# Coarse queries and keys as pair sums of the projected fine ones, on GpSimd

## The chip, the cores and the metric

The kernel runs on one core of a Trainium2 chip. The metric is the time of one execution in microseconds on the device. Engines: TensorE (PE; its weight loads are listed apart as PEld), VectorE (DVE), ScalarE (ACT), GpSimd (POOL), SyncE (SP, which here only issues DMAs).

## The reference, cut to what matters

Four sequences of 512 tokens and width 128 go through two layers: an attention of 16 heads and a gated feed-forward part, then a hierarchical attention, and then a block with a small causal attention and a mixture of eight experts. The change lies in the hierarchical attention, and an edge of it in the two causal ones.

```python
qkv = x @ w_qkv.T                         # 16 heads of 64
q = split_heads(q) * DIM_HEAD ** (-0.5)
qkvs = [(q, k, v)]
for _ in range(num_levels):               # 4 coarse levels here
    q = q.reshape(q.shape[0], -1, 2, DIM_HEAD).mean(2)
    k = k.reshape(k.shape[0], -1, 2, DIM_HEAD).mean(2)
    v = v.reshape(v.shape[0], -1, 2, DIM_HEAD).sum(2)
    qkvs.append((q, k, v))
for lvl, (ql, kl, vl) in enumerate(qkvs):
    # blocks of 16; level 0: the block itself, causal
    # levels 1 to 4: queries of the odd block against keys of the even block of each pair
    S = jnp.einsum('bnid,bnjd->bnij', q2, k1b)
    A = jnp.exp(S - S.max(-1, keepdims=True))
    y = jnp.einsum('bnij,bnjd->bnid', A, v1b)
out = Ysum / (Asum + EPS)[..., None]
```

So a coarse query is the mean of 2, 4, 8 or 16 fine queries. The projection is linear, so one may average first and project then, or project first and average then.

## The kernel before

**Batches and sections.** The four sequences are four batches, one after the other. Each has a `head` (layer 0 and the norms), a `rest` (the hierarchical attention, and then the causal attention of layer 1 with the first maxima of it mixed in), and a `junction` with the next batch. The experts of one batch run beside the head of the next. Every engine has its own instruction list, in an order written out by hand; `product_plan` gives each product its place in PSUM and counts fills and drains of places.

**The hierarchical attention** (`rest`). 16 heads go in G = 4 groups of 4. A group g has three units u = 3g, 3g+1 and 3g+2. A unit works on two tiles of 128 rows: the first two units on the four fine tiles, the third on the two tiles of coarse rows (level 1, and levels 2 to 4 together). For a unit TensorE makes the scores in `hscores` (L1740, 64 matmuls of 32x32 tiles), VectorE adds a mask (`extract`, L1368) and takes the maxima (L1374), GpSimd subtracts them (L787), VectorE transposes (`flip`, L1391), ScalarE takes the exponentials (L1000, L1011), and TensorE weighs the values two units later (`hweigh`, L1774). In `rest` of PE, a unit with u % 3 == 0 weighs before it makes its scores.

**Projections.** `pieces_at(u)` lists the projections that stand in a unit behind its scores: in unit 3g the first piece of values and the four pieces of coarse queries and keys of group g, `("hqk", g, cc, side, 1)`; in unit 3g+1 the two other pieces of values and the first of the four fine pieces of group g+1; in unit 3g+2 the other three. All use one PSUM place with two banks in turn, which ScalarE empties in `take` (L979 for queries and keys, L986 for values). ScalarE's order within a unit is: the first piece, the exponentials of the sums (L1000, waits for GpSimd's subtraction), the second piece, two quarters of the weights (L1011), the third piece, two quarters, the rest of the pieces.

**Coarse rows.** In `head`, GpSimd makes pair sums of the normalised input `xn1T` (L760) and from them three operands of 256 columns in `coarse` (L772): odd blocks scaled by halves for the queries, even blocks scaled for the keys, even blocks unscaled for the values. TensorE projects each group's coarse queries and keys from them (L1714 with `coarse`, 256 columns), and the coarse values (L1720 with `coarse`).

**Maxima of layer 1.** 32 steps of the causal attention's first pass (L1444 and L1447 on PE, L1189 on DVE, banks 4 and 5 in turn) are mixed into units 5 to 12, four to a unit: two before VectorE's `extract` and two behind its `flip`.

**Values' operand.** `v_aug` holds the values of the causal attentions, 32 columns for each head, of which 8 or 4 are values and the others 1; it is the stationary operand in `weigh` (L1478).

Of the kernel before, what the change touches and what calls it, by code (L numbers as in the profile page):

```python
# [120 lines left out]
def pieces_at(u):  # L121


    g, r = u // 3, u % 3
    own = [("hqk", g, cc, side, 1) for cc in range(2) for side in range(2)]
    ahead = projections(g + 1) if g + 1 < G else []
    values = [("hv", g, tp) for tp in range(XT // 2)]
    return (values[:1] + own, values[1:] + ahead[:1], ahead[1:])[r]


def projections(g):


    return [("hqk", g, cc, side, 0) for cc in range(2) for side in range(2)]

# [278 lines left out]
def build(nc, dram, out):  # L414
    ctx = ExitStack()
    with ctx:
# [6 lines left out]
        def sem(name, per_batch=0, prime=False):  # L423
# [47 lines left out]

        coarse = sb("coarse", [P, 3, 2 * P])
        qT = [sb("qT", [P, 2, XT * P])]
        kT = [sb("kT", [P, 2, XT * P])]
        v_h = sb("v_h", [P, 2, XT, GH * HDH])
# [15 lines left out]

        probs_flat = probs[:, :, :, :].rearrange("p a r n -> p (a r) n")
        qT.append(probs_flat[:, 0:3, :].rearrange("p a (h n) -> p (a h) n", h=2).rearrange(
            "p (two k) n -> p two (k n)", two=2))
        kT.append(rot[:, 0:3, :].rearrange("p a (h n) -> p (a h) n", h=2).rearrange(
            "p (two k) n -> p two (k n)", two=2))

# [43 lines left out]
        base_done = sem("base_done", 1)  # L541
        coarse_done = sem("coarse_done", COARSE_STEPS)
        hmax_done = sem("hmax_done", UNITS)
        hsub_done = sem("hsub_done", UNITS)
# [168 lines left out]
        def _(pool):  # L713
# [3 lines left out]

            pool.memset(coarse[:, :, 2 * P - BLOCK:2 * P], 0.0).then_inc(setup_pool[0], 1)
            pool.memset(hidden[:, :, :], 0.0).then_inc(setup_pool[0], 1)
# [24 lines left out]
            def head(b, moe):  # L744
# [20 lines left out]
                for level in range(1, LEVELS + 1):  # L765
                    width = N >> level
                    halves = sums[:, at:at + width].rearrange("p (k two i) -> p k two i", two=2, i=BLOCK)
                    half = width // 2
                    for kind, (odd, power) in enumerate(((1, level), (0, level), (0, 0))):
                        scale = w["halves"][:, power:power + 1].unsqueeze(2)\  # L770
                            .to_broadcast([P, half // BLOCK, BLOCK])
                        pool.tensor_tensor(  # L772
                            coarse[:, kind, to:to + half].rearrange("p (k i) -> p k i", i=BLOCK),
                            halves[:, :, odd, :], scale, ALU.mult).then_inc(coarse_done[0], 1)
                    at, to = at + width, to + half

            def rest(b, after):

                pool.wait_ge(*nth(xn1_done, b, T))
                pool.wait_ge(*nth(out_done, b, 0))  # L780
                pool.tensor_tensor(x1[:, :, :], x_sb[:, :, :],
                                   w["b_out"][:, :].unsqueeze(1).to_broadcast([P, T, D]), ALU.add)\
                    .then_inc(base_done[0], 1)

                for u in range(UNITS):
# [30 lines left out]
        def _(act):  # L816
# [147 lines left out]
            def rest(b, after):  # L964

                def take(key):
# [9 lines left out]
                    if key[0] == "hqk":  # L976
                        _, _, cc, side, ext = key
                        n0, n = (0, N) if ext == 0 else (N, 2 * P)
                        act.activation((qT, kT)[side][g % 2][:, cc, n0:n0 + n], psum[:, bank(b, *key), 0:n],  # L979
                                       ACT.Copy).then_inc(*frees(b, *key))  # L980
                        return
# [128 lines left out]
        def _(dve):  # L1110
# [305 lines left out]
        def _(pe):  # L1416
# [53 lines left out]
            def weigh(b, a, g, i):  # L1470
# [232 lines left out]
            def rest(b, after):  # L1703

                def project(key):
                    k = product(b, *key)
                    g = key[1]
                    if key[0] == "hqk":
                        _, _, cc, side, ext = key
                        lhs = w["qkv"][:, side * H * HDH + (2 * g + cc) * P:][:, 0:P]  # L1710
                        if g == 0 and ext == 1:
                            pe.wait_ge(*nth(coarse_done, b, COARSE_STEPS))
                        rhs, n = (xn1T[:, :], N) if ext == 0 else (coarse[:, side, :], 2 * P)
                        pe.matmul(psum[:, k, 0:n], lhs, rhs, start=True, stop=True).then_inc(*ends(b, *key))  # L1714
                        return
                    for i in range(2):
                        t = 2 * key[2] + i
                        lhs = xn1T[:, t * P:(t + 1) * P] if t < T else \
                            coarse[:, 2, (t - T) * P:(t - T + 1) * P]
                        ins = pe.matmul(psum[:, k, i * GH * HDH:(i + 1) * GH * HDH], lhs,  # L1720
# [4 lines left out]
                def hscores(u):  # L1725

                    g, tp = u // 3, u % 3
                    k = product(b, "hs", u)
                    if tp != 1:

                        pe.wait_ge(*drain(b, "hqk", g, 1, 1, 0 if tp == 0 else 1))

                    pe.ldweights(ident_b[:, :], tile_position=(0, 0))
                    for m in range(GH):
                        i, c = divmod(m, 2)
                        for q in range(4):
                            at = (2 * tp + i) * P + 32 * q
                            for r in range(R):
                                rows = slice(64 * r, 64 * r + 64)
                                ins = pe.matmul(psum[32 * q:32 * q + 32, k + r, m * 32:(m + 1) * 32],  # L1740
                                                qT[g % 2][rows, c, at:at + 32], kT[g % 2][rows, c, at:at + 32],
                                                start=True, stop=True)
                    ins.then_inc(*ends(b, "hs", u))
# [69 lines left out]
STACK_DMAS = (2 * 6 * R + R, 2 * 6 * R + R + 2 * R)  # L1813
COARSE_STEPS = LEVELS * 4
ROUTE_SUB = T + 1
# [6 lines left out]
    "qk0": [P, 4, P], "v0": [P, P], "o0": [P, P], "rope0": [P, 2, N], "ident": [P, P],  # L1822
    "bo": [P, P], "neg_half": [P, T], "eps": [P, 2, T], "halves": [P, LEVELS + 1],
# [3 lines left out]
    "rope1": [P, 2, N], "band": [P, 2, 32], "scatter": [P, 2, N], "numbers": [P, EXPERTS],  # L1827
}
# [19 lines left out]
def constants():  # L1848
# [5 lines left out]
    c["eps"] = np.stack([np.full((P, T), e, np.float32) for e in (LN_EPS, RMS_EPS)], 1)  # L1854
    c["halves"] = np.tile((0.5 ** np.arange(LEVELS + 1)).astype(np.float32), (P, 1))
    row, col = (p % 32)[:, None], np.arange(32)[None, :]
    same = row // BLOCK == col // BLOCK
    c["band"] = np.stack([np.where(same & (col <= row), 0.0, NEG), np.where(same, 0.0, NEG)], 1).astype(np.float32)
    scatter = np.zeros((P, 2, N), np.float32)
# [57 lines left out]
```

## Time and profile before

| | |
|---|---|
| median of three runs | 1025.08 us (1024.88 to 1026.16) |
| the profiled execution, its own time | 1026.91 us |
| its span, first to last instruction | 1025.0 us |
| mean granted TensorE clock | 0.975 of full speed |
| PE busy | 911.8 us, 89% |
| DVE busy | 550.9 us, 54% |
| ACT busy | 486.9 us, 48% |
| POOL busy | 92.3 us, 9% |
| first hierarchical part (batch 1) | 124.3 to some 191 us |

How to read it: the span is what the trace covers, the time of the execution is 1.9 us more. Busy shares are means over the span; PE's are modelled ends of pipelined matmuls. An operation in single precision on PE shows as two records.

### The profile page before, as it was taken

What the parts mean: (1) busy time and instruction counts of PE and PEld (TensorE: products, weight loads), DVE (VectorE), ACT (ScalarE), POOL (GpSimd) and SP (SyncE); (2) the same over time, 40 slices, a digit from 0 to 9 for tenths busy, and PEclk for the clock granted to TensorE, in tenths of its full rate; (3) what the DMA queues carried; (4) which work ended last, traced back from release to release, by engine and by line L of the source; (5) the groups of instructions that cost most, each with busy time, mean ns of one, the idle gap of its engine ahead of it and who ended that gap; (6) DMA issues with size and microseconds to landing.
All of it is one profiled execution on the core that took longest, in us unless ns stands there. A gap on an engine that the chain in (4) does not pass through costs nothing.

```text
span 1025.0 us, 22897 instructions
## 1 busy us (share of the span) xinstructions
PE 911.8 (89%) x9381; PEld 561.6 (55%) x9496; DVE 550.9 (54%) x1517; ACT 486.9 (48%) x906; POOL 92.3 (9%) x167
## 2 busy tenths in 40 slices
PE   4488799899989999999999989999998989989797
PEld 2145366565554656656554656656454556656554
DVE  5472335665684535673686434664667253565243
ACT  1145277553236377643426457654414547655221
POOL 4000310000000211000000210100000031000000
PEclk9699699999999999999999999999999999999799
DMA  8300010001300020000400020000310011000000
GB/s 282 111 2 18 11 33 2 3 2 19 46 2 1 2 70 2 3 2 3 63 1 2 1 51 21 3 2 2 45 19 3 2 35 26 2 3 2 1 0 11
DMA packets 22743, 23.30 MB, mean 23 GB/s; under 512 B 5232, under 2 KB 21488, under 8 KB 22128
## 3 DMA queue, kind: packets, MB, share of 16 engines
q1 hardware_dynamic: 20192, 19.40, 8.2%
q10 hardware_dynamic: 2448, 2.43, 0.8%
q8 instruction: 75, 1.23, 0.5%
q14 instruction: 28, 0.23, 0.1%
HBM read 9.24 MB, written 1.05 MB: 10 GB/s over the span
## 4 chain that ended last, share of the span: by engine, by line
PE 72%; DVE 12%; ACT 8%; issue 4%; DMA 1%; ACTq 1%; POOL 1%; SPq 0%; DVEq 0%; POOLq 0%
PE psum L1568 10%; PE psum L1478 8%; PE psum L1714 6%; PE psum L1444 6%; DVE maxima L1189 5%; PE psum L1463 5%; PE psum L1774 4%; PE psum L1581 4%; PE psum L1720 4%; PE psum L1740 3%; PE psum L1517 3%; PE psum L1447 2%; PE psum L1466 2%; DVE wide L1287 2%; PE psum L1487 2%
## 5 line engine op out<-in xcount | busy, mean ns | idle before, releaser
L1189 DVE TENSOR_REDUCE maxima<-psum 128x1 f32<-128x128 f32 (+3 forms) x512 | 229.8, 484 | 111.5 <-PE psum L1447 110.3
L855 ACT ACTIVATE probs<-psum 128x1024 f32<-128x1024 f32 (+3 forms) x256 | 174.3, 705 | 166.1 <-PE psum L1466 166.1
L1444 PE MATMUL psum<-ks,qs 128*128 128x128 bf16 (+3 forms) x469 | 131.3, 301 | 26.6 <-DMA ks<-parts 11.2
L1568 PE MATMUL psum<-hT,w_w 128*128 128x512 f32 x256 | 125.4, 614 | 3.8 <-DVE wide L1287 3.4
L1447 PE MATMUL psum<-hidden,ident_b 128*128 128x128 bf16 x512 | 108.9, 221 | 8.4 <-DVE maxima L1189 6.5
L1463 PE MATMUL psum<-qs,ks 128*128 128x256 bf16 (+3 forms) x488 | 105.4, 297 | 9.7 <-DVE maxima L1189 3.6
L1444 PEld LDWEIGHTS psum<-ks,qs 128*128 128x128 bf16 x512 | 49.5, 98 | 111.0 <-DVE maxima L1189 73.2
L1478 PE MATMUL psum<-probs,v_aug 128*32 128x512 f32 (+3 forms) x1024 | 95.2, 444 | 0.0
L1011 ACT ACTIVATE a_bd<-sT 32x256 f32<-32x256 f32 x192 | 78.7, 410 | 2.5
L1581 PEld LDWEIGHTS psum<-w_w,wide 128*128 128x128 f32 x512 | 64.2, 192 | 23.7 <-issue 19.0
L1581 PE MATMUL psum<-w_w,wide 128*128 128x128 f32 x512 | 69.4, 279 | 3.5 <-issue 3.5
L1714 PE MATMUL psum<-xn1T,w_qkv 128*128 128x512 f32 x128 | 68.5, 643 | 3.9 <-DVE x L1103 3.9
L1466 PE MATMUL psum<-hidden,ident_b 128*128 128x128 bf16 x512 | 69.8, 220 | 0.2 <-issue 0.2
L1568 PEld LDWEIGHTS psum<-hT,w_w 128*128 128x128 f32 x256 | 44.5, 194 | 45.1 <-issue 32.8
L1466 PEld LDWEIGHTS psum<-hidden,ident_b 128*128 128x128 bf16 x512 | 47.6, 98 | 25.5 <-issue 1.1
L1447 PEld LDWEIGHTS psum<-hidden,ident_b 128*128 128x128 bf16 x512 | 50.8, 99 | 18.3 <-issue 13.9
L1774 PE MATMUL psum<-a_bd,v_h 128*64 128x128 f32 (+3 forms) x1024 | 58.6, 256 | 0.0
L1774 PEld LDWEIGHTS psum<-a_bd,v_h 128*64 128x64 f32 x1024 | 49.5, 137 | 12.5 <-issue 7.0
L1463 PEld LDWEIGHTS psum<-qs,ks 128*128 128x128 bf16 x512 | 40.3, 99 | 28.2 <-ACT probs L855 15.0
L885 ACT ACTIVATE xn<-psum 128x512 f32<-128x512 f32 x32 | 19.1, 598 | 71.8 <-PE psum L1568 71.8
L1368 DVE TENSOR_TENSOR s<-psum,w_band 128x256 f32<-128x256 f32 x48 | 20.2, 421 | 58.2 <-PE psum L1740 58.2
L1714 PE MATMUL psum<-coarse,w_qkv 128*128 128x256 f32 x128 | 43.2, 420 | 9.1 <-ACT kT L979 3.4
(148 smaller groups left out, 1208.1 us busy)
## 6 DMA issues: line engine op xcount, KB each, us to landing
w_w<-in_w SPq DMA_DIRECT2D x3, 1024.0 KB, 8.5
qs<-parts SPq DMA_DIRECT2D x48, 64.0 KB
ks<-parts SPq DMA_DIRECT2D x36, 64.0 KB
w_qkv<-in_qkv SPq DMA_DIRECT2D x1, 1536.0 KB, 6.9
qs<-parts SPq DMA_DIRECT2D x48, 32.0 KB
ks<-parts SPq DMA_DIRECT2D x48, 32.0 KB
x_sb<-in_x SPq DMA_DIRECT2D x4, 256.0 KB, 3.0
qs<-m_hi SPq DMA_DIRECT2D x64, 2.0 KB
```

Of the source, the lines that this page charges most:

```text
L855: act.activation(probs[:, n % P_RING, :, 0:width], psum[:, k:k + R, 0:width], ACT.Exp, scale=(1.0 / HD0, 1.0 / HD1 ** 0.5)[a])\
L1011: ins = act.activation(a_bd[rows, u % 2, :, rows], sT[rows, u % 2, :, :], ACT.Exp, scale=HDH ** -0.5)
L1189: dve.tensor_reduce(maxima[:, g % 2, at:at + 1], s, AX.X, ALU.max)\
L1444: pe.matmul(psum[:, k, 0:(t + 1) * P], qs[:, C * r + c, t * P:(t + 1) * P], ks[:, c, 0:(t + 1) * P], start=True, stop=True)
L1447: pe.matmul(psum[:, k, t * P:(t + 1) * P], ident_b[:, :], hidden[:, 0, :], start=False, stop=True, skip_group_check=True).then_inc(*ends(b ...
L1463: pe.matmul(psum[:, k + r, 0:N - kb * P], ks[:, c, kb * P:(kb + 1) * P], qs[:, C * r + c, kb * P:N], start=True, stop=True)
L1466: ins = pe.matmul(psum[:, k + r, 0:P], ident_b[:, :], hidden[:, 1, :], start=False, stop=True, skip_group_check=True)
L1478: ins = pe.matmul(psum[32 * j:32 * j + 32, k, kb * P:N], v_aug[:, kb, g * GH + j, :], probs[:, n % P_RING, r, 0:N - kb * P], start=(kb == ...
L1568: ins = pe.matmul(psum[:, k + i, :], w[("w1", "w3")[i]][:, e, fc * P:(fc + 1) * P], hT[:, :], start=True, stop=True)
L1581: ins = pe.matmul(psum[:, k, t * P:(t + 1) * P], wide[:, 2 * (e % 2) + fc, t * P:(t + 1) * P], w["w2"][:, e * FC1 + fc, :], start=(t == 0 ...
L1714: pe.matmul(psum[:, k, 0:n], lhs, rhs, start=True, stop=True).then_inc(*ends(b, *key))
L1774: ins = pe.matmul(to, v, rhs, start=(t == 0), stop=(level == LEVELS), skip_group_check=True)
```

## The change

- The pieces of coarse queries and keys are gone, with their matmuls on PE and their evacuations on ACT. `pieces_at` puts two pieces of values in unit 3g, the third and two fine pieces of the next group in unit 3g+1, and the other two in unit 3g+2.
- GpSimd sums neighbouring columns of the projected fine queries (`side` 0) behind its subtraction of unit 3g, and those of the keys (`side` 1) behind that of unit 3g+1: four additions each, each waiting for the one before. For the queries four copies follow, which put the odd blocks side by side. The sums lie in the same buffers behind the fine columns.
- PE's scores of unit 3g+2 wait for all twelve of these steps. Coarse keys are read where they lie, with a stride.
- The scale of the means (a power of four for each level) is applied by VectorE with the mask of the coarse unit: two `scalar_tensor_tensor` of half the columns each, with a third mask row, in place of one `tensor_tensor`.
- In `head`, GpSimd only copies the even blocks for the values (one operation a level and not three).
- `v_aug` has 12 columns a head, and the weighing matmuls write 12 partitions.

```diff
-    own = [("hqk", g, cc, side, 1) for cc in range(2) for side in range(2)]
     values = [("hv", g, tp) for tp in range(XT // 2)]
-    return (values[:1] + own, values[1:] + ahead[:1], ahead[1:])[r]
+    return (values[:2], values[2:] + ahead[:2], ahead[2:])[r]
...
-        v_aug = sb("v_aug", [P, T, H, 32])
+        v_aug = sb("v_aug", [P, T, H, 12])
...
-                    for kind, (odd, power) in enumerate(((1, level), (0, level), (0, 0))):
...
-                        pool.tensor_tensor(
-                            coarse[:, kind, to:to + half].rearrange("p (k i) -> p k i", i=BLOCK),
-                            halves[:, :, odd, :], scale, ALU.mult).then_inc(coarse_done[0], 1)
+                    pool.tensor_copy(coarse[:, to:to + half].rearrange("p (k i) -> p k i", i=BLOCK),
+                                     halves[:, :, 0, :]).then_inc(coarse_done[0], 1)
...
+                def pair_sums(g, side):
+
+                    for cc in range(2):
+                        pool.wait_ge(*drain(b, "hqk", g, cc, side))
+                    x = (qT, kT)[side][g % 2]
+                    src, width = x[:, :, 0:N], N // 2
+                    for level in range(1, LEVELS + 1):
+                        pair = src.rearrange("p c (n two) -> p c n two", two=2)
+                        to = x[:, :, level_at(level):level_at(level) + width]
+                        if level > 1:
+                            pool.wait_ge(*nth(pairs_done, b, PAIR_STEPS * g + 2 * LEVELS * side + level - 1))
+                        pool.tensor_tensor(to, pair[:, :, :, 0], pair[:, :, :, 1], ALU.add)\
+                            .then_inc(pairs_done[0], 1)
+                        src, width = to, width // 2
+                    if side == 1:
+                        return
+                    pool.wait_ge(*nth(pairs_done, b, PAIR_STEPS * g + LEVELS))
+                    at = WIDTH
+                    for level in range(1, LEVELS + 1):
+                        half = max(N >> level + 1, 2 * BLOCK)
...
+                        pool.tensor_copy(to if level == LEVELS else to.rearrange("p c (k i) -> p c k i", i=BLOCK), odd)\
+                            .then_inc(pairs_done[0], 1)
+                        at += half
+
                 for u in range(UNITS):
                     pool.wait_ge(*nth(hmax_done, b, u + 1))
...
+                    if u % 3 < 2:
+                        pair_sums(u // 3, u % 3)
...
+                        for i in range(2):
+                            ins = dve.scalar_tensor_tensor(
+                                out=to[:, :, 64 * i:64 * i + 64], in0=psum[:, k:k + R, 64 * i:64 * i + 64],
+                                scalar=w["levels"][:, i:i + 1],
...
-                    ins = pe.matmul(psum[32 * j:32 * j + 32, k, kb * P:N], v_aug[:, kb, g * GH + j, :],
+                    ins = pe.matmul(psum[32 * j:32 * j + 12, k, kb * P:N], v_aug[:, kb, g * GH + j, :],
...
+                    elif tp == 2:
+                        pe.wait_ge(*nth(pairs_done, b, PAIR_STEPS * (g + 1)))
```

## Rows read from the trace of the kernel before

**Rows 1.** PE's scores, units 0 to 11, batch 1: start, duration, engine, line
```profile
124.28 0.76 PE L1740 MATMUL psum<-kT,qT 64*32 64x32 f32 x64 [1.00 <-ACT kT L979]
...
132.74 0.91 PE L1740 MATMUL psum<-kT,qT 64*32 64x32 f32 x64
138.88 0.76 PE L1740 MATMUL psum<-rot,probs 64*32 64x32 f32 x64 [0.28 <-ACT rot L979]
...
148.81 0.76 PE L1740 MATMUL psum<-rot,probs 64*32 64x32 f32 x64
155.80 0.76 PE L1740 MATMUL psum<-kT,qT 64*32 64x32 f32 x64
160.76 0.76 PE L1740 MATMUL psum<-kT,qT 64*32 64x32 f32 x64
166.63 0.76 PE L1740 MATMUL psum<-kT,qT 64*32 64x32 f32 x64
173.61 0.76 PE L1740 MATMUL psum<-rot,probs 64*32 64x32 f32 x64
...
183.79 0.36 PE L1740 MATMUL psum<-rot,probs 64*32 64x32 f32 x32
```

**Rows 2.** PE by form, 124 to 184 us: busy, mean ns, idle before
```profile
L1714 PE MATMUL psum<-coarse,w_qkv 128*128 128x256 f32 x32 | 10.8, 420 | 2.2 <-ACT kT L979 0.8 <-ACT rot L979 0.8 <-ACT v_h L986 0.5
```

**Rows 3.** GpSimd by form, the whole span
```profile
L740 POOL TENSOR_TENSOR x_sb<-x_sb,w_bo 128x512 f32<-128x512 f32 x4 | 5.1, 1267 | 16.9 <-DVE xn L1135 16.9
L772 POOL TENSOR_TENSOR coarse<-probs,w_halves 128x128 f32<-128x128 f32 x12 | 4.5, 402 | 0.3
...
L772 POOL TENSOR_TENSOR coarse<-probs,w_halves 128x64 f32<-128x64 f32 x12 | 3.2, 294 | 0.0
...
L760 POOL TENSOR_TENSOR probs<-xn1T 128x256 f32<-128x256 f32 x4 | 2.5, 614 | 0.0
...
L760 POOL TENSOR_TENSOR probs<-probs 128x128 f32<-128x128 f32 x4 | 1.8, 457 | 0.3
L715 POOL MEMSET v_aug<- 128x2048 f32 x1 | 1.8, 1806 | 0.0
...
L760 POOL TENSOR_TENSOR probs<-probs 128x64 f32<-128x64 f32 x4 | 1.4, 349 | 0.3
```

**Rows 4.** Timeline: GpSimd's subtraction in units 0 and 7; VectorE and PE in unit 8
```profile
126.04 0.62 POOL L787 TENSOR_TENSOR s<-s,hmx 128x256 f32<-128x256 f32 x1 [13.09 <-DVE hmx L1374]
...
163.60 0.62 POOL L787 TENSOR_TENSOR s<-s,hmx 128x256 f32<-128x256 f32 x1 [5.43 <-DVE hmx L1374]
...
171.29 0.56 DVE L1189 TENSOR_REDUCE maxima<-psum 128x1 f32<-128x384 f32 x1 [0.42 <-PE psum L1447]
...
172.11 0.38 PE L1444 MATMUL psum<-ks,qs 128*128 128x512 bf16 x1
```

**Rows 5.** VectorE by form: the mask's addition, and the nearest form of the new one
```profile
L1103 DVE SCALAR_TENSOR_TENSOR x<-psum,route,x 128x128 f32<-128x128 f32 x128 | 35.8, 341 | 9.1 <-PE psum L1581 9.1
...
L1368 DVE TENSOR_TENSOR s<-psum,w_band 128x256 f32<-128x256 f32 x48 | 20.2, 421 | 58.2 <-PE psum L1740 58.2
```

**Rows 6.** PE's weight loads by form: 32 columns, and 16
```profile
L1478 PEld LDWEIGHTS psum<-probs,v_aug 128*32 128x32 f32 x1024 | 21.0, 108 | 16.9 <-issue 7.5 <-ACT probs L855 2.1
...
L1453 PEld LDWEIGHTS psum<-w_ident,maxima 128*16 128x16 f32 x32 | 2.9, 89 | 1.9 <-issue 1.6
```

**Rows 7.** PE's timeline at three gaps (idle before in brackets)
```profile
28.24 1.13 PE L1604 MATMUL psum<-xnT,f_gate 128*128 128x512 f32 x2 [2.80 <-DVE wide L1327]
...
42.11 0.29 PE L1444 MATMUL psum<-ks,qs 128*128 128x128 bf16 x1 [11.20 <-DMA ks<-parts]
...
103.84 1.15 PE L1436 MATMUL psum<-w_ident,xn 128*128 128x128 f32 x4 [4.04 <-DVE xn L1135]
```

**Rows 8.** Stretches of 2 us: length, busy of PE, PEld, DVE, ACT, POOL; then granted clock
```profile
30.00:32.00 2.00, 0.92 (x2) 0.00 (x0) 0.00 (x0) 0.00 (x0) 0.00 (x0) 0.50 0.56 152
...
46.00:48.00 2.00, 1.22 (x10) 0.59 (x10) 1.91 (x5) 0.00 (x0) 0.00 (x0) 0.89 0.00 0
```

More of the change, by code:

```diff
@@ L124, in pieces_at, with level_at, coarse_keys @@
     g, r = u // 3, u % 3
-    own = [("hqk", g, cc, side, 1) for cc in range(2) for side in range(2)]
     ahead = projections(g + 1) if g + 1 < G else []
     values = [("hv", g, tp) for tp in range(XT // 2)]
-    return (values[:1] + own, values[1:] + ahead[:1], ahead[1:])[r]
+    return (values[:2], values[2:] + ahead[:2], ahead[2:])[r]
 def projections(g):
-    return [("hqk", g, cc, side, 0) for cc in range(2) for side in range(2)]
+    return [("hqk", g, cc, side) for cc in range(2) for side in range(2)]
+def level_at(level):
+    return (N, N + N // 2, N + N // 2 + N // 4 + N // 16, N + N // 2 + N // 4)[level - 1]
+def coarse_keys(x, t, q):
+    at, level = (2 * q, 1) if t == T else (2 * q, 2) if q < 2 else (0, q + 1)
+    n0 = level_at(level) + 2 * BLOCK * at
+    if level == LEVELS:
+        return x[:, n0:n0 + 2 * BLOCK]
+    return x[:, n0:n0 + 4 * BLOCK].rearrange("p (k two i) -> p k two i", two=2, i=BLOCK)[:, :, 0, :]
 def in_turn(pieces, steps):
@@ L470, in build @@
         cT = xnT
-        coarse = sb("coarse", [P, 3, 2 * P])
-        qT = [sb("qT", [P, 2, XT * P])]
-        kT = [sb("kT", [P, 2, XT * P])]
+        coarse = sb("coarse", [P, 2 * P])
+        qT = [sb("qT", [P, 2, WIDTH + 2 * P])]
+        kT = [sb("kT", [P, 2, WIDTH])]
         v_h = sb("v_h", [P, 2, XT, GH * HDH])
@@ L490, in build @@
         h1T = o_sb
[L492 to L496, printed above, removed]
+        qT.append(probs[:, :, :, :].rearrange("p a r n -> p (a r n)")[:, 0:2 * (WIDTH + 2 * P)]            .rearrange("p (two n) -> p two n", two=2))
+        kT.append(rot[:, :, :].rearrange("p a n -> p (a n)")[:, 0:2 * WIDTH].rearrange(
+            "p (two n) -> p two n", two=2))
         sums = probs[:, 0, 0, 0:480]
@@ L716, in _ @@
             pool.memset(a_bd[:, :, :, :], 0.0).then_inc(setup_pool[0], 1)
-            pool.memset(coarse[:, :, 2 * P - BLOCK:2 * P], 0.0).then_inc(setup_pool[0], 1)
+            pool.memset(coarse[:, 2 * P - BLOCK:2 * P], 0.0).then_inc(setup_pool[0], 1)
             pool.memset(hidden[:, :, :], 0.0).then_inc(setup_pool[0], 1)
@@ L783, in rest @@
                     .then_inc(base_done[0], 1)
+                def pair_sums(g, side):
[17 more added lines that the diff above has]
+                        half = max(N >> level + 1, 2 * BLOCK)
+                        n0 = level_at(level)
+                        odd = x[:, :, n0:n0 + 2 * half].rearrange(
+                            "p c (k two i) -> p c k two i", two=2, i=BLOCK)[:, :, :, 1, :] if level < LEVELS else \
+                            x[:, :, n0 + BLOCK:n0 + 3 * BLOCK]
+                        to = x[:, :, at:at + half]
+                        pool.tensor_copy(to if level == LEVELS else to.rearrange("p c (k i) -> p c k i", i=BLOCK), odd)\
+                            .then_inc(pairs_done[0], 1)
+                        at += half
                 for u in range(UNITS):
@@ L976, in take @@
                     if key[0] == "hqk":
-                        _, _, cc, side, ext = key
-                        n0, n = (0, N) if ext == 0 else (N, 2 * P)
-                        act.activation((qT, kT)[side][g % 2][:, cc, n0:n0 + n], psum[:, bank(b, *key), 0:n],
+                        _, _, cc, side = key
+                        act.activation((qT, kT)[side][g % 2][:, cc, 0:N], psum[:, bank(b, *key), :],
                                        ACT.Copy).then_inc(*frees(b, *key))
@@ L1708, in project @@
                     if key[0] == "hqk":
-                        _, _, cc, side, ext = key
+                        _, _, cc, side = key
                         lhs = w["qkv"][:, side * H * HDH + (2 * g + cc) * P:][:, 0:P]
[L1711 to L1714, printed above, removed]
+                        pe.matmul(psum[:, k, :], lhs, xn1T[:, :], start=True, stop=True).then_inc(*ends(b, *key))
                         return
+                    if g == 0 and key[2] == T // 2:
+                        pe.wait_ge(*nth(coarse_done, b, COARSE_STEPS))
                     for i in range(2):
@@ L1718, in project @@
                         lhs = xn1T[:, t * P:(t + 1) * P] if t < T else \
-                            coarse[:, 2, (t - T) * P:(t - T + 1) * P]
+                            coarse[:, (t - T) * P:(t - T + 1) * P]
                         ins = pe.matmul(psum[:, k, i * GH * HDH:(i + 1) * GH * HDH], lhs,
@@ L1813 @@
 STACK_DMAS = (2 * 6 * R + R, 2 * 6 * R + R + 2 * R)
-COARSE_STEPS = LEVELS * 4
+COARSE_STEPS = LEVELS * 2
+PAIR_STEPS = 3 * LEVELS
+WIDTH = 2 * N - N // 16
 ROUTE_SUB = T + 1
@@ L1822 @@
     "qk0": [P, 4, P], "v0": [P, P], "o0": [P, P], "rope0": [P, 2, N], "ident": [P, P],
-    "bo": [P, P], "neg_half": [P, T], "eps": [P, 2, T], "halves": [P, LEVELS + 1],
+    "bo": [P, P], "neg_half": [P, T], "eps": [P, 2, T], "levels": [P, 2],
     "qkv": [P, 3 * H * HDH], "out": [P, 8, P], "b_out": [P, P], "g1": [P, 1], "g2": [P, 1],
@@ L1826 @@
     "w1": [P, EXPERTS, F], "w3": [P, EXPERTS, F], "w2": [P, EXPERTS * FC1, P],
-    "rope1": [P, 2, N], "band": [P, 2, 32], "scatter": [P, 2, N], "numbers": [P, EXPERTS],
+    "rope1": [P, 2, N], "band": [P, 3, 32], "scatter": [P, 2, N], "numbers": [P, EXPERTS],
 }
@@ L1854, in constants @@
     c["eps"] = np.stack([np.full((P, T), e, np.float32) for e in (LN_EPS, RMS_EPS)], 1)
-    c["halves"] = np.tile((0.5 ** np.arange(LEVELS + 1)).astype(np.float32), (P, 1))
+    level = np.array([2, 2, 3, 4])[p // 32]
+    c["levels"] = np.stack([np.full(P, 0.25), 0.25 ** level], 1).astype(np.float32)
     row, col = (p % 32)[:, None], np.arange(32)[None, :]
     same = row // BLOCK == col // BLOCK
-    c["band"] = np.stack([np.where(same & (col <= row), 0.0, NEG), np.where(same, 0.0, NEG)], 1).astype(np.float32)
+    c["band"] = np.stack([np.where(same & (col <= row), 0.0, NEG), np.where(same, 0.0, NEG), np.where(same, 0.0, NEG)], 1).astype(np.float32)
     scatter = np.zeros((P, 2, N), np.float32)
```

33 lines of the change are left out of this document (21 added, 12 removed).

## The prediction

> **What bounds the kernel now.** I read the engines' shares first: PE is busy 89% of the span, no other engine over 54%. That says little of one stage, so I followed the chain of waits through the hierarchical part of batch 1 (124 to 191 us): almost all of it is PE, with short pieces of ACT and DVE. There PE's scores serve as milestones [rows 1]. Call A the time from the scores of unit 3g to those of unit 3g+2, and B from there to the next group's. A is 8.46, 9.93, 10.83 and 10.18 us for g = 0 to 3 (132.74 − 124.28, and so on), B is 6.14, 6.99 and 6.98 us for g = 0 to 2. The reader is to see that PE sets this pace with the removed work in it: the coarse projections are 32 records in the first batch's part, 10.8 us busy and 2.2 us of waits for ACT's evacuations [rows 2].
>
> **What is removed.** In group 2 the scores of unit 7 start 4.96 us after those of unit 6 [rows 1]; scores, one piece of values and two maxima steps fill about 2 of these, the four coarse pieces with their waits about 2.9. If only PE counted, 4 groups in 4 batches would give 16 × 2.9 = 46 us less. Moved pieces of values cost what they cost now.
>
> **What takes its place: GpSimd's chain.** GpSimd starts its first subtraction 126.04 − 124.28 = 1.76 us after the scores start [rows 4, 1] and takes 0.62 us. Behind it come the queries' sums, then the subtraction of unit 3g+1, then the keys' sums, and only then PE may make the coarse scores. All of this is serial, on one engine.
>
> The trace has no addition of 512 elements in pairs. The same pair addition takes 614 ns for 256 elements, 457 for 128 and 349 for 64; a plain one of 512 takes 1267 [rows 3]. The four new ones have 512, 256, 128 and 64 elements (two rows of heads each). First one: 1.03 us if 256 elements more cost what the slope from a base of 0.2 gives (0.2 + 2 × 0.414), 1.27 by the plain one; I take 1.10, nearer to the same access form. The others 0.61, 0.46 and 0.35, with three semaphore steps of 0.08: 2.8 us a side (2.6 to 3.0). Copies of 256, 128, 64 and 64 elements: not below the rate of the memset (1806 ns for 2048, so some 0.83 us for all four with its base), not above the two-input operations of such sizes (614, 402, 294, 294 ns: 1.6 us) [rows 3]; between, 1.15. So the queries' side is 2.8 + 0.05 + 1.15 = 4.0 us (3.45 to 4.65).
>
> The new A = 1.76 + 0.62 + 4.0 + 0.62 + 2.8 + 0.3 (semaphore, the identity's load, first scores) = 10.1 us, bounds 9.3 and 10.95, and the same for every group. In unit 3g+1 its maxima come at some 4.7 us (groups 0 and 1) or 5.95 us, the offset of 163.60 − 160.76 = 2.84 us behind scores that now start at 3.1 [rows 4, 1]; GpSimd is free only at 6.4. So the subtraction, VectorE's transposition behind it, two maxima steps behind that and ACT's exponentials are late by 0.4 to 1.7 us, which nobody misses, since PE waits for the sums anyway. The four A together go from 39.4 to 40.4 us: **+1.0 us a batch**. PE's own work would have arrived at 6.8, 8.2, 9.3 and 7.1 us, so it stands idle 3.3, 1.9, 0.8 and 3.0 us.
>
> The Trainium skill (GPSIMD Engine Reference, section 3.1) gives an addition with two inputs 2.6 cycles an element on GpSimd, about 2.2 ns, where the 256-element row above gives 1.6. By it a side would be some 3.1 us and A 10.7, an estimate, which is the slow rival below.
>
> **B gets shorter.** Unit 3g+2 has two pieces behind it and not three. In group 0 that is PE's and ACT's time: 6.14 becomes 5.1. In groups 1 and 2 four maxima steps stand in it, and VectorE takes over: the second late maximum starts 4.66 us after the scores and lasts 0.56, and PE's next 512-column step needs its bank; from that step to the next scores it is 1.50 us (173.61 − 172.11) [rows 4, 1]. With one wait for PE gone (0.4) and the mask's two halves in place of one operation (0.28 + 0.34 against 0.42: +0.2 [rows 5]), B is about 6.6, not 5.9. Behind group 3 the chain is VectorE's, so +0.2. Together −1.0 − 0.4 − 0.4 + 0.2 = **−1.6 us a batch**. So −0.6 with A, and −2.4 us for four batches.
>
> **The clock.** PE's new idle stretches come at a price. A gap of 2.80 us before 28.24 was followed by a granted clock of 0.50, that is 1.2 GHz, in the stretch from 30, though dense work stood behind the gap [rows 7, 8]; the one of 4.04 us before 103.84 likewise. When work resumed at 42.11, the clock came back only within the stretch from 46 (0.89), 4 us later [rows 7, 8]. I count a fall in groups 0 and 3 (gaps of 3.3 and 3.0 us) and leave the others (1.9 and 0.8) without. A fall costs half of the PE time in it: 4 us if PE sets the pace all through, 2.0 us; in group 0 it does for two thirds (1.3), behind group 3 VectorE does for half or more (0.85). That is 2.15 a batch, **+8.6 us**. Bounds: nothing, and 3.5 a batch with group 1 too.
>
> The Trainium skill (TensorE: Matmul & The Clock Gate, Why this matters for your kernels) tells one to keep gaps out from between bursts of matmuls, since the clock drops behind them. By that rule the removal of PE work buys nothing where it only makes a gap; the rows above agree.
>
> **The rest.** Weight loads of 12 columns: 108 ns now for 32, 89 for 16 [rows 6]. The loads of a group of eight run nearly together, so at most one in eight counts: 128 × 0.02 = 2.4 us, at least nothing; −1.0. The scores' strided keys, 32 columns from a few rows, change nothing. ACT loses 64 evacuations of 0.38 us, which had cover except for the waits already counted. Fewer GpSimd operations in `head` end some 2 us sooner; the first coarse use comes 15 us later, so nothing. The smaller memset lies beside the DMA of constants: nothing.
>
> **Sum.** 1026.91 − 2.4 + 8.6 − 1.0 = 1032.1 for the profiled execution. That execution is 1.8 us above the median of 1025.08, so 1030.3: about **1030 us**, slower by 0.5%. A change within 0.2% (2 us) could not be told from none.
>
> **Rivals.**
> 1. *The sums are quick.* If the first addition is 1.03, the shorter ones are a little quicker and the copies run near the memset's rate, A is about 9.5: 4 × 0.6 = 2.4 less a batch, so −3.0 − 0.25, and the gaps shrink to 2.7 and 2.4, with at most one fall a batch (+1.3). That is −8 to −13, about 1014 us. For it: the 256-element pair addition is as quick as a broadcast one [rows 3]. Against: 512 elements in one operation show 1267. It decides from A = 9.8 on, that is where both sides together fall from 6.8 to 6.5 us.
> 2. *The clock holds.* The chain is as reckoned, but PE's 3 us gaps bring no fall: −3.4, 1021.7 us. For it: only two lone gaps to judge by. Against: both fell.
> 3. *The sums are slow*, 3.1 us a side and 1.4 for the copies, A = 10.8: +2.8 − 0.6 = 2.2 a batch, falls of 2.5 a batch, in all 8.8 + 10 − 1 = +18, 1043 us. For it: the 512-element row. Against: the pair rows.
>
> **How the numbers follow.** The forecast 0.42, its own range 1026 to 1036; rival 1 0.22; rival 2 0.16; rival 3 0.20. The range from 1012 to 1045 takes in the middle of each and leaves out the bounds' ends (1008 with everything low, 1050 with everything high). Faster: rival 1 and most of rival 2, 0.33. Within 0.2%: the ends of rival 2 and of the forecast, 0.11. Slower: 0.56.
>
> **What would show it.** GpSimd's rows of pair additions with 512 elements near 1.1 us and four copies adding to 1.15; scores of units 3g+2 waiting for POOL, 10.1 us behind those of 3g, in all groups alike; B of 5.1 and 6.6; PE busy down by some 43 us with hardly anything gained; a granted clock of 0.50 in stretches behind the units 2 and 11, mean below 0.975; DVE's coarse mask in pairs of 0.3. I am wrong if the copies cost next to nothing, if GpSimd's additions with two rows of heads carry another base, or if the clock stays at 1.00 through gaps of 3 us.

## The result and the profile after

Measured side by side, four runs each, the kernel before has a median of 1024.98 us (1023.84 to 1026.16) and the changed one 1018.01 us (1016.58 to 1020.44). The ratio is 0.9916 with an interval of 0.9896 to 0.9935: the change is **0.8% faster**, 7.0 us by the medians and 8.6 by the ratio, where the forecast was 0.5% slower. The profiled execution of the changed kernel took 1020.44 us, its span is 1018.0 us, its mean granted clock 0.963.

The first part of the page after: busy time of each engine, and the shares of the chain that ended last.

```profile
PE 892.7 (88%) x9320; PEld 544.2 (53%) x9368; DVE 554.2 (54%) x1533; ACT 464.7 (46%) x842; POOL 171.2 (17%) x327
...
PE 54%; POOL 13%; issue 13%; DVE 12%; ACT 3%; DMA 2%; ACTq 1%; SPq 0%; POOLq 0%; DVEq 0%
```

GpSimd is busy 171 us where it was busy 92, and holds 13% of the chain. PE's busy time fell by 19 us only. A part of what stayed ran at half the clock: experiment 2 does the same work with the clock up and is busy 879.7 us, 13 less. The rest of the difference is in part one of the trace: that of the kernel before lacks 67 records of 512-column matmuls of the causal attention (43 of 128 in L1444, 24 of 128 in L1463).

The milestones of [rows 1] in the changed kernel, PE's scores in batch 1: start, duration, engine, line, and in brackets the idle time before and what ended it.

```profile
125.69 0.76 PE L1796 MATMUL psum<-kT,qT 64*32 64x32 f32 x64 [0.95 <-ACT kT L1019]
128.30 0.76 PE L1796 MATMUL psum<-kT,qT 64*32 64x32 f32 x64
135.00 0.89 PE L1796 MATMUL psum<-kT,qT 64*32 64x32 f32 x64 [2.63 <-POOL kT L806]
142.31 0.76 PE L1796 MATMUL psum<-rot,probs 64*32 64x32 f32 x64
...
151.62 0.76 PE L1796 MATMUL psum<-rot,probs 64*32 64x32 f32 x64 [1.58 <-POOL rot L806]
158.40 0.76 PE L1796 MATMUL psum<-kT,qT 64*32 64x32 f32 x64
...
167.71 0.76 PE L1796 MATMUL psum<-kT,qT 64*32 64x32 f32 x64 [0.33 <-POOL kT L806]
174.49 0.76 PE L1796 MATMUL psum<-rot,probs 64*32 64x32 f32 x64
...
183.80 0.76 PE L1796 MATMUL psum<-rot,probs 64*32 64x32 f32 x64 [0.96 <-POOL rot L806]
```

Every third unit waits for POOL, and A is 9.31, 9.31, 9.31 and 9.31 us (135.00 − 125.69, and so on), against 8.46, 9.93, 10.83 and 10.18 before; in batches 2 to 4 group 0 takes 9.44 to 9.49 and the others 9.30 or 9.31. One length for four different loads of PE is the mark of a chain that doesn't run through PE. Its own timeline, GpSimd in group 0:

```profile
127.44 0.62 POOL L826 TENSOR_TENSOR s<-s,hmx 128x256 f32<-128x256 f32 x1 [16.06 <-DVE hmx L1425]
128.02 2.58 POOL L806 TENSOR_TENSOR qT<-qT 128x512 f32<-128x512 f32 x4
130.66 0.99 POOL L820 COPY qT<-qT 128x256 f32<-128x256 f32 x4
131.61 0.62 POOL L826 TENSOR_TENSOR s<-s,hmx 128x256 f32<-128x256 f32 x1
132.19 2.58 POOL L806 TENSOR_TENSOR kT<-kT 128x512 f32<-128x512 f32 x4
```

From the first scores to the subtraction 1.75 us, then 0.58, 2.64, 0.95, 0.58 and 2.58 from start to start, the last to its end, and 0.23 to the coarse scores: 9.31. The single operations, by form over the whole span (busy, mean ns, idle before), are what [rows 3] had to stand in for:

```profile
L806 POOL TENSOR_TENSOR qT<-qT 128x512 f32<-128x512 f32 x8 | 8.3, 1040 | 0.0
L806 POOL TENSOR_TENSOR qT<-qT 128x256 f32<-128x256 f32 x8 | 4.9, 613 | 0.6
L820 POOL COPY qT<-qT 128x64 f32<-128x64 f32 x16 | 3.3, 239 | 0.0
L806 POOL TENSOR_TENSOR qT<-qT 128x128 f32<-128x128 f32 x8 | 3.2, 399 | 0.6
L820 POOL COPY qT<-qT 128x256 f32<-128x256 f32 x8 | 3.2, 398 | 0.5
L820 POOL COPY qT<-qT 128x128 f32<-128x128 f32 x8 | 2.4, 297 | 0.0
L806 POOL TENSOR_TENSOR qT<-qT 128x64 f32<-128x64 f32 x8 | 2.3, 293 | 0.6
```

Stretches of 2 us behind units 2 and 11 of batch 1, the columns as in [rows 8]:

```profile
132.00:134.00 2.00, 0.37 (x1) 0.00 (x0) 0.45 (x1) 1.71 (x5) 1.84 (x4) 1.00 0.20 50
134.00:136.00 2.00, 1.00 (x66) 1.04 (x69) 0.00 (x0) 1.32 (x3) 0.69 (x2) 0.51 0.15 38
136.00:138.00 2.00, 2.00 (x17) 1.67 (x17) 1.50 (x5) 0.00 (x0) 0.62 (x1) 0.50 0.21 53
138.00:140.00 2.00, 2.00 (x3) 0.90 (x4) 0.30 (x1) 0.17 (x1) 0.00 (x0) 0.50 0.22 56
...
186.00:188.00 2.00, 2.00 (x16) 1.20 (x14) 1.56 (x6) 0.47 (x2) 0.62 (x1) 0.50 0.03 8
```

PE stands idle for 2.63 us before the scores at 135.00, and the granted clock is 0.50 (1.2 GHz) from about 134, still within that wait, to nearly 141. It is 0.50 again behind unit 11, though the wait there is 0.96 us only; a wait of 0.91 us for VectorE lies 1.4 us before it, and PE is busy for 2.13 of the 4 us from 180 to 184. The first fall stands in all four batches, the second in three (not in the third), and none behind the gaps of 1.58 and 0.33 us. Hence B is 7.31, 6.78 and 6.78 us: group 0's B is longer than before (6.14) with less work in it. Over the four batches it is 7.31, 6.26, 7.45 and 6.43 us, as the slow stretch lasts about twice as long in batches 1 and 3 as in the other two.

VectorE's mask took these rows (busy, mean ns, idle before):

```profile
L1409 DVE TENSOR_TENSOR s<-psum,w_band 128x256 f32<-128x256 f32 x32 | 13.5, 422 | 35.1 <-PE psum L1796 35.1
...
L1417 DVE SCALAR_TENSOR_TENSOR s<-psum,w_levels,w_band 128x128 f32<-128x128 f32 x32 | 9.6, 343 | 13.1 <-PE psum L1796 13.1
```

### The profile page after: what moved, and what is told of

It is laid out like the page before. It is cut to its first block, busy times and chain, and to the rows that moved or that the text cites. A ratio compares the mean times of both kernels' runs of the same rounds, so it can differ in the third digit from the quotient of the medians.

```text
span 1018.0 us, 22840 instructions
## 1 busy us (share of the span) xinstructions
PE 892.7 (88%) x9320; PEld 544.2 (53%) x9368; DVE 554.2 (54%) x1533; ACT 464.7 (46%) x842; POOL 171.2 (17%) x327
## 4 chain that ended last, share of the span: by engine, by line
PE 54%; POOL 13%; issue 13%; DVE 12%; ACT 3%; DMA 2%; ACTq 1%; SPq 0%; POOLq 0%; DVEq 0%
PE psum L1619 10%; PE psum L1529 8%; PE psum L1495 6%; DVE maxima L1229 5%; PE psum L1514 5%; PE psum L1632 4%; PE psum L1568 3%; POOL s L826 3%; PE psum L1517 2%; POOL kT L806 2%; POOL rot L806 2%; POOL probs L806 2%; POOL qT L806 2%; DVE wide L1327 2%; PE psum L1498 2%
## 5 line engine op out<-in xcount | busy, mean ns | idle before, releaser
L1495 PE MATMUL psum<-ks,qs 128*128 128x128 bf16 (+3 forms) x512 | 146.9, 311 | 36.1 <-DVE maxima L1229 15.0
L1514 PE MATMUL psum<-qs,ks 128*128 128x256 bf16 (+3 forms) x512 | 109.9, 300 | 8.0 <-ACT probs L896 3.4
L1529 PE MATMUL psum<-probs,v_aug 128*12 128x512 f32 (+3 forms) x1024 | 93.1, 436 | 0.0
L1762 PE MATMUL psum<-xn1T,w_qkv 128*128 128x512 f32 x128 | 73.7, 686 | 5.0 <-DVE x L1143 3.9
L1829 PE MATMUL psum<-a_bd,v_h 128*64 128x128 f32 (+3 forms) x1024 | 65.1, 273 | 0.4 <-issue 0.4
L1829 PEld LDWEIGHTS psum<-a_bd,v_h 128*64 128x64 f32 x1024 | 54.7, 146 | 15.0 <-issue 10.4
L826 POOL TENSOR_TENSOR s<-s,hmx 128x256 f32<-128x256 f32 x48 | 29.6, 617 | 135.6 <-DVE hmx L1425 135.6
```

Of the source, the lines that this page charges most:

```text
L1495: pe.matmul(psum[:, k, 0:(t + 1) * P], qs[:, C * r + c, t * P:(t + 1) * P], ks[:, c, 0:(t + 1) * P], start=True, stop=True)
L1514: pe.matmul(psum[:, k + r, 0:N - kb * P], ks[:, c, kb * P:(kb + 1) * P], qs[:, C * r + c, kb * P:N], start=True, stop=True)
L1529: ins = pe.matmul(psum[32 * j:32 * j + 12, k, kb * P:N], v_aug[:, kb, g * GH + j, :], probs[:, n % P_RING, r, 0:N - kb * P], start=(kb == ...
L1829: ins = pe.matmul(to, v, rhs, start=(t == 0), stop=(level == LEVELS), skip_group_check=True)
```

## The experiments

My theory after the result: the mechanism is the one predicted (GpSimd's serial chain sets A, PE's long gaps bring the clock down), and the sign turned on the length of the chain, 9.31 and not 10.1 us, with a smaller part from the weight loads. Rival: PE's removed work is worth something after all, and the weight loads or the mask explain the rest.

**1. The values' operand alone.** The kernel before with `v_aug` 12 columns wide, and nothing else of the change.

```diff
-        v_aug = sb("v_aug", [P, T, H, 32])
+        v_aug = sb("v_aug", [P, T, H, 12])
...
-                    ins = pe.matmul(psum[32 * j:32 * j + 32, k, kb * P:N], v_aug[:, kb, g * GH + j, :],
+                    ins = pe.matmul(psum[32 * j:32 * j + 12, k, kb * P:N], v_aug[:, kb, g * GH + j, :],
```

> The kernel before with one edit: the values' operand has 12 columns a head and not 32. Theory (a weight load of 12 columns is shorter, and one load in each group of eight shows): the groups of eight go from 1.00, 0.78, 0.57 and 0.36 us to 0.98, 0.77, 0.55 and 0.34, 128 groups, so 2 to 2.6 us faster, some 1022.7. Rival (the loads are hidden altogether): within 0.5 us of before.

Measured: 1023.81 against 1026.83 us, ratio 0.9969 (0.9958 to 0.9981), so −3.1 us (1.9 to 4.3). The rival (hidden altogether) falls. The weight loads of this form take 90 ns in the changed kernel (before 108, [rows 6]):

```profile
L1529 PEld LDWEIGHTS psum<-probs,v_aug 128*12 128x12 f32 x1024 | 16.6, 90 | 17.2 <-issue 7.5 <-ACT probs L896 2.2
```

Groups of eight such matmuls in the chain that ended last, in this experiment (start, length, what):

```profile
218.91 0.98 PE psum L1478 x8
...
229.27 0.34 PE psum L1478 x8
```

Before, these two kinds of group took 1.00 and 0.36 us. One load in eight shows, as reckoned, and it shows in the groups of every length: 128 × 0.02 is some 2.5 us, which lies inside the interval.

**2. The sums earlier.** The changed kernel, in which GpSimd sums a group's queries ahead of the subtraction of its unit 3g (they have been projected in the unit before), and the keys one unit earlier as well. Nothing else moves; the work is the same.

```diff
+                pair_sums(0, 0)
                 for u in range(UNITS):
...
-                    if u % 3 < 2:
-                        pair_sums(u // 3, u % 3)
+                    if u % 3 == 0:
+                        pair_sums(u // 3, 1)
+                    if u % 3 == 2 and u + 1 < UNITS:
+                        pair_sums(u // 3 + 1, 0)
```

> The changed kernel, with the queries' sums of a group behind the subtraction of the unit before the group, and the keys' sums behind the subtraction of the group's first unit; the same operations, one unit earlier. Theory (GpSimd's chain sets A at 9.31 us): the wait for the sums goes, A falls to PE's own arrival, about 6.8, 8.2, 9.2 and 8.0 us in groups 0 to 3, the granted clock stays at 1.00 in these stretches, B of group 0 is 5.2 and not 6.3 to 7.4; per batch 2.5 + 1.1 + 0.1 + 1.3 for A and 1.5 to 2 for the clock, together some 26 us: about 992 us. Rival (PE's scores are late because of the evacuations or VectorE): A stays within 0.5 us of 9.31 and the time within 5 us of 1018.

Measured: 995.26 us, ratio 0.9698 (0.9685 to 0.9711). PE's scores in batch 1:

```profile
125.12 0.76 PE L1799 MATMUL psum<-kT,qT 64*32 64x32 f32 x64 [0.99 <-ACT kT L1022]
...
132.81 0.76 PE L1799 MATMUL psum<-kT,qT 64*32 64x32 f32 x64
137.60 0.76 PE L1799 MATMUL psum<-rot,probs 64*32 64x32 f32 x64
...
145.88 0.76 PE L1799 MATMUL psum<-rot,probs 64*32 64x32 f32 x64
152.66 0.76 PE L1799 MATMUL psum<-kT,qT 64*32 64x32 f32 x64
```

The waits for POOL are gone in all four batches, A is 7.69, 8.28, 8.91 and 8.27 us, and the stretch from 125 to 190 us has a granted clock of 1.00 (0.92 in the changed kernel). B of group 0 is 4.79, the others still 6.78. A of group 0 was expected at 6.8: its first subtraction now starts 2.84 us behind the scores (127.96 − 125.12) and not 1.75, since the queries' sums stand ahead of it, and PE waits there 1.07 us for ACT, whose work stands behind that subtraction. Still the place of GpSimd's chain alone is worth 22 us (0.9698 against 0.9916), the waits and the falls of the clock behind them together. Against the kernel before it is 31 us, 3.1 of them the weight loads': taking the coarse projections off PE is then worth some 28 of the 46 us that PE's share had promised.

**3. The gaps filled.** The changed kernel with matmuls that nobody reads put in PE's wait of groups 0 (four) and 3 (two). They change no result.

```diff
                     elif tp == 2:
+                        if g in (0, G - 1):
+                            for i in range(4 if g == 0 else 2):
+                                pe.matmul(psum[:, 0, 2 * P:4 * P], w["qkv"][:, 0:P], w["qkv"][:, P:3 * P],
+                                          start=True, stop=True)
                         pe.wait_ge(*nth(pairs_done, b, PAIR_STEPS * (g + 1)))
```

> The changed kernel with matmuls that nobody reads put ahead of PE's wait for the sums: four of 128x256 in group 0 (2.1 us), two in group 3. They keep the array at work in the gap and shorten nothing. Theory (the gap lets the clock fall): the granted clock stays at 1.00 behind unit 2, B of group 0 is 5.3 us in all batches and not 6.3 to 7.4, 1 to 2 us a batch, so 4 to 8 us faster than the changed kernel. Rival (the clock falls for another reason, or its fall costs nothing because PE waits for others): the time does not move, or grows by the filler.

Measured: 1010.32 us, ratio 0.9834 (0.9821 to 0.9847), which is 0.0082 below the changed kernel's ratio: −8.4 us, and some 2.4 us either way from the two intervals (7.7 us by the medians). PE's timeline in group 0 and two stretches there:

```profile
134.21 1.89 PE L1785 MATMUL psum<-w_qkv 128*128 128x256 f32 x8
136.93 0.27 PE L1800 MATMUL psum<-kT,qT 64*32 64x32 f32 x12 [0.82 <-POOL kT L806]
```

```profile
134.00:136.00 2.00, 2.00 (x9) 1.33 (x7) 0.45 (x1) 1.71 (x5) 1.84 (x4) 1.00 0.19 51
136.00:138.00 2.00, 1.18 (x72) 1.13 (x74) 0.06 (x1) 1.32 (x3) 0.69 (x2) 1.00 0.15 38
```

The idle time before the scores is 0.82 and not 2.63 us, the clock stays at 1.00, A is 9.24, and B of group 0 falls from 7.31 to 4.78 (141.71 − 136.93 by the next scores), in all four batches. Behind unit 11 the clock stays at 1.00 as well. More work on PE, and 8 us less time. One thing doesn't fit the list of places in the prediction: in batch 4 of this profile the clock fell in group 1 instead, behind a gap of 1.63 us:

```profile
854.71 0.76 PE L1800 MATMUL psum<-rot,probs 64*32 64x32 f32 x64 [1.63 <-POOL rot L806]
...
863.18 0.76 PE L1800 MATMUL psum<-kT,qT 64*32 64x32 f32 x64
```

That B is 8.47 us, 1.7 more than in the other batches, and the profiled execution (1015.21 us) is 4.9 above the median of the runs. Another 2 us of these lie ahead of the first scores of batch 1 (127.69 for 125.69 us), where the two kernels are alike. Why the clock fell behind this gap and not behind those of 1.06 to 1.56 us in the other batches stays open.

**4. The chain longer.** The changed kernel with two copies of 256 elements that nobody reads, between the queries' sums and their copies. If only the length of the chain made the difference between forecast and result, this must bring the forecast back.

```diff
+                    for i in range(2):
+                        pool.tensor_copy(spare[i][:, :, :].rearrange("p c (k i) -> p c k i", i=BLOCK),
+                                         x[:, :, N:N + 2 * P].rearrange(
+                                             "p c (k two i) -> p c k two i", two=2, i=BLOCK)[:, :, :, 1, :])
                     at = WIDTH
```

> The changed kernel with two more copies of 256 elements into a buffer that nobody reads, among GpSimd's steps between the queries' sums and their copies, some 0.36 us each: the chain gets as long as the prediction took it to be, A about 10.05 us. Theory (only the length of GpSimd's chain was mis-sized, the rest of the sum holds): 16 groups x 0.75 = 12 us more than the changed kernel, 1030 us, the predicted time. Rival (part of the chain has cover, or the gain comes from another step): clearly less than 8 us more.

Measured: 1030.11 us, ratio 1.0038 (1.0023 to 1.0053). GpSimd and PE in group 0:

```profile
130.14 0.74 POOL L814 COPY spare<-qT 128x256 f32<-128x256 f32 x2
130.82 0.99 POOL L825 COPY qT<-qT 128x256 f32<-128x256 f32 x4
```

```profile
124.97 0.90 PE L1801 MATMUL psum<-kT,qT 64*32 64x32 f32 x64 [0.91 <-ACT kT L1024]
...
135.15 0.82 PE L1801 MATMUL psum<-kT,qT 64*32 64x32 f32 x64 [3.30 <-POOL kT L807]
```

A is 10.18, 9.99, 9.99 and 9.97 us (mean 10.03), 0.72 a group over 9.31. 16 × 0.72 is 11.5 us, and the time rose by 12.5 (ratios 1.0038 and 0.9916). In group 1 of this batch the clock fell as well, behind a gap of 2.25 us, and B is 8.41 there for 6.78, so a part of the rise is that. With A near the value predicted the time is about the one predicted, 1030 us: the ratio of the forecast, 1.0051, lies inside the interval.

**5. The scale on GpSimd.** The kernel of experiment 2, with the queries' four copies turned into multiplications by a constant, and VectorE's mask one addition again as before the change.

```diff
-                        pool.tensor_copy(to if level == LEVELS else to.rearrange("p c (k i) -> p c k i", i=BLOCK), odd)\
-                            .then_inc(pairs_done[0], 1)
+                        pool.tensor_scalar(to if level == LEVELS else to.rearrange("p c (k i) -> p c k i", i=BLOCK),
+                                           odd, 0.25 ** level, None, ALU.mult).then_inc(pairs_done[0], 1)
```

> The kernel with the sums one unit earlier, and the scale moved: GpSimd's copies of the odd query blocks multiply by the power of four of their level, and VectorE's coarse mask is one addition again. Theory (the mask's two halves lie on VectorE's chain of units 3g+2): 0.2 us less in B of groups 1 and 2 and behind group 3, so B is 6.6 and not 6.78, 0.6 us a batch, some 2.4 us faster than e2_sums_earlier. Rival (they have cover): within 1 us of it.

Measured: 1012.72 us, ratio 0.9868 (0.9849 to 0.9888), 17 us slower than experiment 2, where the theory had it 2.4 us faster and the rival within 1 us. GpSimd by form:

```profile
L820 POOL TENSOR_SCALAR qT<-qT 128x256 f32<-128x256 f32 x8 | 6.8, 852 | 0.7
```

and the timeline of group 0:

```profile
126.45 2.36 POOL L820 TENSOR_SCALAR qT<-qT 128x256 f32<-128x256 f32 x4
128.77 0.61 POOL L827 TENSOR_TENSOR s<-s,hmx 128x256 f32<-128x256 f32 x1
...
130.37 1.13 PE L1754 MATMUL psum<-xn1T,w_qkv 128*128 128x512 f32 x2 [1.35 <-ACT v_h L1029]
132.56 2.08 PE L1754 MATMUL psum<-xn1T,w_qkv 128*128 128x512 f32 x2 [1.07 <-ACT v_h L1029]
134.57 0.89 PE L1788 MATMUL psum<-kT,qT 64*32 64x32 f32 x64
```

The multiplication takes 852 ns where the copy takes 398, the chain of four 2.36 and not 0.99 us. PE doesn't wait for POOL here. The subtraction stands behind the multiplications, ACT's exponentials behind the subtraction, ACT's evacuation of a piece of values behind the exponentials, and PE's next piece behind that: A is 10.03, 9.66, 9.27 and 8.64 us. Over the four batches the A add up to 15.7 us more than in experiment 2. The clock falls in group 0 of batch 1 (0.70 from 130 to 135) and of batch 2, and in group 1 of batch 3. Against the batches without a fall that is some 4.5 us, 1.4 of them within the 15.7. B of groups 1 and 2 is 6.78 and 6.79 us although the mask is a single addition of 422 ns again: the 0.2 us of the two halves has cover there. Behind group 3 it has none: from the scores of unit 11 to the first ones of the next batch it is 178.88 to 178.90 us in experiment 2 and 178.70 to 178.72 here.

**6. One piece later.** The kernel of experiment 2, with the second fine piece moved from unit 3g+1 to unit 3g+2, where it stood before the change.

```diff
-    return (values[:2], values[2:] + ahead[:2], ahead[2:])[r]
+    return (values[:2], values[2:] + ahead[:1], ahead[1:])[r]
```

> The kernel with the sums one unit earlier, and the second fine piece of the next group back in unit 3g+2, as before the change. Theory (with the sums out of the way PE's own work sets A, and VectorE's maxima set B in groups 1 and 2): A of groups 1 and 2 falls by up to 1.05 us, from 8.3 and 8.9 to some 7.3 and 7.9, B there stays at 6.8 to 7.0; in group 0 B grows by what A loses. Some 1.7 us a batch, 6 to 7 us faster than e2_sums_earlier. Rival (PE sets B too): B grows by what A loses, within 1.5 us of it.

Measured: **986.21 us, ratio 0.9599 (0.9581 to 0.9618)**, the fastest kernel of this study. PE's scores:

```profile
123.71 0.76 PE L1799 MATMUL psum<-kT,qT 64*32 64x32 f32 x64 [1.00 <-ACT kT L1022]
...
129.91 0.76 PE L1799 MATMUL psum<-kT,qT 64*32 64x32 f32 x64 [0.64 <-POOL kT L806]
135.90 0.76 PE L1799 MATMUL psum<-rot,probs 64*32 64x32 f32 x64 [0.28 <-ACT rot L1022]
...
142.52 0.76 PE L1799 MATMUL psum<-rot,probs 64*32 64x32 f32 x64
149.53 0.76 PE L1799 MATMUL psum<-kT,qT 64*32 64x32 f32 x64
```

A is 6.20, 6.62, 8.00 and 8.27 us, B 5.99, 7.01 and 6.98. In groups 1 and 2 the piece costs 0.2 us in B, since VectorE sets the pace there and PE has room, and gives back 1.7 and 0.9 in A; in group 0 it costs 1.2 and gives 1.5. The gain over experiment 2 is 9 us where 6 to 7 were expected. The changed placing of the pieces was a loss by itself once the sums come early. Against the kernel before it is now 40 us or, less the 3.1 of the weight loads, some 37 of the 46 us.

**7. Both.** Experiments 5 and 6 together.

> Both edits of e5_scale_on_gpsimd and e6_piece_later on the kernel with the sums one unit earlier. Theory: the two gains add where VectorE's chain still sets B: 8 to 9 us faster than e2_sums_earlier, some 986 us. Rival: with a third piece in unit 3g+2 PE sets B, the mask's cost has cover, and the time is that of e6_piece_later.

Measured: 1003.13 us, ratio 0.9774 (0.9749 to 0.9799): again 17 us slower than with the copies, and neither what the theory nor what the rival said. A is 7.61, 7.26, 9.27 and 9.52 us. The price of the multiplications is about the same wherever the piece stands.

## Why the prediction was wrong

**The step that failed is the size of GpSimd's chain**, "10.1 us, bounds 9.3 and 10.95". It measured 9.31, the lower bound. Its terms: the queries' side 3.59 us for 4.0 (the sums 2.58 for 2.8, the copies 0.99 for 1.15), the keys' sums 2.58 for 2.8, 0.08 less for what follows the subtractions, 0.23 for 0.3 at the end; the start was 1.75 for 1.76. The first addition took 1.04 us, the value from the slope (1.03), and not 1.10, for which I had leant toward the plain addition's 1267 ns. The two shortest took 399 and 293 ns. That is the rate of the broadcast ones (402, 294) and not of the earlier pair sums (457, 349) [rows 3]. Three of the four guesses for the additions were off by some 0.06 us and the copies by 0.16, all in one direction; the addition of 256 elements took 613 ns as taken. The four A of a batch add up to 37.2 to 37.4 us where 40.4 was forecast, 12.2 us in all. That is as much as the distance from 1030 to 1018, and experiment 4 shows it from the other side; the other errors, below, cancel nearly, which is luck. The sign was forecast to turn at A = 9.8, so a shortfall of 0.3 us a group was enough for it.

**The removed and the moved work** came out as reckoned: the waits for POOL are 2.63, 1.58, 0.33 and 0.96 us. The 3.3, 1.9, 0.8 and 3.0 predicted, less the 0.8 by which the chain is shorter, would be 2.5, 1.1, 0.0 and 2.2, so PE's own work came up to 0.5 us earlier than I had reckoned in groups 0 to 2, and in group 3, where it waits for VectorE too, 1.2 us later. It changed nothing in A, as PE waits in all four.

**B** was forecast as 5.1 in group 0 at full clock and 6.6 in groups 1 and 2; it is 4.78 (experiment 3) and 6.78. VectorE's maxima do set the latter: PE's 512-column step starts 5.28 us behind the scores, and the next scores 1.50 later, as reckoned; the first part was taken for 5.1. The errors cancel. The mask's halves were named as 0.2 of this, and experiment 5 doesn't bear that out; the 0.2 named behind group 3 it does.

**The clock** was nearly right in place and in sum: 8.4 us by experiment 3 for 8.6 predicted, though by luck: neither the size of a fall nor, for the second place, its reason was right. The fall behind unit 11 was derived from a gap of 3.0 us, and it came in three batches of four behind two gaps of under 1 us. The split was off too: in group 0 the falls made B 7.31, 6.26, 7.45 and 6.43 us, 2.1 more than 4.78 in the mean, where 1.3 was reckoned. A fall behind unit 11 cost 0.3 to 0.5 us, where 0.85 was reckoned: from unit 11's scores to the next batch's first it is 179.35 and 179.33 us behind the falls of batches 1 and 2, and 178.88 behind batch 3, which had none, as in experiments 2 and 3 (178.88 to 178.92). In experiments 2 and 3 the long gap is gone or filled, and the clock stays up behind it. The Trainium skill (TensorE: Matmul & The Clock Gate, Why this matters for your kernels) asks for bursts without gaps between them. The traces agree, though not every gap brought a fall: those of up to 1.58 us in group 1 of the changed kernel did not, the one of 1.63 us in experiment 3 did.

**The weight loads** gave 3.1 us for 1.0; I had put the term between nothing and 2.4 without a reason for the middle.

**The sum again**, with terms from the two profiled executions, whose spans differ by 7.0 us (1025.0 and 1018.0). Over the four batches A adds up to 149.37 us after and 158.65 before: −9.3. B at full clock is 4 × 18.34 = 73.4 against 80.1: −6.7. The falls in group 0 give +8.3. From unit 11's scores to the next batch, or to the end, it is −0.8 together, in which are the weight loads (−2.6 there in experiment 1's profile), the falls behind unit 11 (+1.2) and the mask's halves (+0.7, experiment 2 against experiment 1). The first scores of batch 1 come 1.4 us later (125.69 for 124.28): −9.3 − 6.7 + 8.3 − 0.8 + 1.4 = −7.1, as measured within the rounding. The last term is not shown to be the change's: in the changed kernel and its six variants, alike on PE up to there, these scores came between 122.25 and 127.69 us.

**The rivals.** Rival 1 (A about 9.5, at most one fall a batch, 1014 us) had the right sign and nearly the right A, and put its border at 9.8; but seven falls came in the four batches all the same. What came is its chain with the forecast's clock. Rival 2 (the clock holds) falls by the stretches at 0.50, rival 3 (the sums are slow) by the row of 1040 ns. The rival named before the experiments has a small part only: the weight loads are 3.1 us, and the mask's halves cost 0.7.

The Trainium skill (GPSIMD Engine Reference, section 3.1) gives 2.6 cycles an element, about 2.2 ns; the row of 512 elements above gives 1040 / 512 = 2.0 ns with its base, and from 256 to 512 elements 1.7 ns each. The measurement decides.

## What to carry to other kernels

Work that is moved from the busiest engine to an idle one is worth what the new chain leaves: write the chain out from end to end, and if its bounds reach past the point where the sign turns, give the two signs nearly even chances (here 0.56 for slower, 0.33 for faster). Then look for where in the idle engine's order the new work can stand: here the same operations ahead of a wait and not behind it, and one piece moved back, turned 0.8% into 4%. When a gap on PE remains, its price is the gap and the slow stretch behind it; here matmuls that nobody reads were worth 8 us.

## What the runs showed of the hardware

On GpSimd a multiplication of 256 elements by a constant takes 852 ns (experiment 5), of 128 and 64 elements 527 and 368, where a copy takes 398, 297 and 239 (changed kernel), and an addition of two inputs 613, 399 and 293: the multiplication, with one input from memory, is the slowest of the three, though it reads and writes in the same pattern as the copy. Why was not tried. The addition of 256 elements isn't always 613 ns: where the queries' sums come early, in experiments 2, 5, 6 and 7, the eight of groups 0 and 2 take 776 to 778 ns in the mean, and those of the other groups 612; what slows them stays open.

A plain addition of 512 elements takes 1267 ns, one in pairs with the neighbouring column 1040: in these two forms the strided read costs nothing.
